# Relational graph layers: the edge norm looked up per edge, or multiplied in per type and node after the sums

### What does this kernel compute?

```python
def _rgcn_layer(x, src, dst, et, Wr, Wroot, b):
    xW = jnp.einsum('nd,rdh->rnh', x, Wr)
    m = xW[et, src]
    seg = dst * R + et
    counts = segment_sum(ones, seg, num_segments=N * R)
    norm = 1.0 / jnp.maximum(counts, 1.0)
    m = m * norm[seg][:, None]
    agg = segment_sum(m, dst, num_segments=N)
    return agg + x @ Wroot + b
```

### What does the change do?

The one-hot is no longer multiplied with a norm. Instead the 16 x 12 norms of each chunk's node range are stored to a table in DRAM (by SyncE, two groups ahead, in layer 0), and in every layer they are read back for each group, 1,920 bytes repeated to each of 64 partitions, twice (one half of the types for each half of the partitions). The step that takes the sums out of PSUM moves from ScalarE to VectorE and multiplies by them. The look-up for each edge is gone. The spread one-hot has 5 buffers, not 3.

```diff
-                            if look and not (last and s + 2 >= SLOTS):
-                                turn_types(pe, n + 2, ss, ii)
                             sums(i, s)
-                            if look and not (last and s + 2 >= SLOTS):
-                                look_up(pe, n + 2, ss, ii)
...
+                    def store_norms(i, s):
+                        n = i * SLOTS + s
+                        for c in range(C):
+                            node = sp.value_load(chunk_base[0:1, bass.ds(n * C + c, 1)], min_val=0, max_val=NP - 1)
+                            sp.dma_start(norms_table[bass.ds(n, 1), :, c * CW:(c + 1) * CW].rearrange("o r n -> (o r) n"),
+                                         cnt[:, bass.ds(node, CW)]).then_inc(norms_out[s], 16)
+
+                    def fetch_norms(i, s):
+                        n = i * SLOTS + s
+                        if fill:
+                            sp.wait_ge(norms_out[s], i * (16 * C) + 16 * C)
+                            nc.sync.sem_inc(sp_go, 1)
+                        at_least(sp, sums_ready, n - SLOTS + 1)
+                        nc.sync.sem_inc(sp_go, 1)
+                        for h in range(2):
+                            r = slice(h * (R // 2), (h + 1) * (R // 2))
+                            frm = norms_table[bass.ds(n, 1), r, :] if first_round else norms_round[r, :].unsqueeze(0)
+                            sp.dma_start(norm_in[h * D:(h + 1) * D, s].rearrange("p r c n -> p r (c n)"),
+                                         frm.to_broadcast([D, R // 2, U])).then_inc(norms_in[s], 16)
...
                         for s in range(SLOTS):
+                            if fill and not (last and s + AHEAD >= SLOTS):
+                                store_norms(*step(i, s, AHEAD))
                             if not first:
                                 sp.wait_ge(gathered[s], i * (16 * C))
                             sp.dma_start(idx_ring[:, s, :], idx[:, columns(i, s)]).then_inc(idx_ready[s], 16)
+                            fetch_norms(i, s)
...
-                    def keep_sums(i, s):
-                        n = i * SLOTS + s
-                        act.wait_ge(sums_made, n + 1)
-                        at_least(act, nodes_made, n - 1)
-                        at = sums_bank[s] * BANK
-                        nc.scalar.copy(sums_sb[:, TRIPLE[s]].rearrange("p r c n -> p c r n"),
-                                       ps[:, at:at + C * HALF].rearrange("p (c r n) -> p c r n", c=C, n=CW)
-                                       ).then_inc(sums_ready, 1)
...
                             ins = nc.vector.tensor_scalar(hot[:, TRIPLE[s], c, :], iota[:, 1:2 * HALF + 1], key[:, k],
-                                                          norm[:, k], ALU.is_equal, ALU.mult)
+                                                          None, ALU.is_equal)
...
+                    def norm_sums(i, s):
+                        n = i * SLOTS + s
+                        at = sums_bank[s] * BANK
+                        dve.wait_ge(sums_made, n + 1)
+                        dve.wait_ge(norms_in[s], i * 32 + 32)
+                        at_least(dve, nodes_made, n - 1)
+                        nc.vector.tensor_tensor(sums_sb[:, TRIPLE[s]], ps[:, at:at + C * HALF].rearrange(
+                            "p (c r n) -> p r c n", c=C, n=CW), norm_in[:, s], ALU.mult).then_inc(sums_ready, 1)
...
-                        at_least(dve, window_made, n - 1)
-                        nc.vector.tensor_scalar(spread[:, TRIPLE[s], :], iota[0:U, 0:W], shift[:, bass.ds(n, 1)], None,
+                        at_least(dve, window_made, n - SLOTS + 1)
+                        nc.vector.tensor_scalar(spread[:, s, :], iota[0:U, 0:W], shift[:, bass.ds(n, 1)], None,
...
                             if not (last and s + 1 >= SLOTS):
-                                ii, ss = step(i, s, 1)
-                                if look:
-                                    norm_of_group(dve, n + 1, ss, ii)
-                                make_hot(ii, ss)
+                                make_hot(*step(i, s, 1))
                             make_spread(i, s)
                             if not (first and s < 1) and (count or rank):
                                 take_buckets(*step(i, s, -1))
                             if not (last and s + 1 >= SLOTS) and (count or rank):
                                 make_buckets(*step(i, s, 1))
+                            norm_sums(i, s)
                             if not (first and s < 2):
                                 add_window(*step(i, s, -2))
```

More of the change, by code:

```diff
@@ L41 @@
 RING = 3 * C * 3 * HALF
-SIDE = 3 * C * W + GE
+SIDE = C * BK + 3 * C * BK // 2 + 1
+AHEAD = 2
 assert NSG % SITER == 0 and BK * C <= BANK and BK <= P and P * C >= NG
@@ L79, in gnn_program @@
     shift_main = nc.dram_tensor("shift_main", (U, NG), F32, kind="Internal").ap()
+    norms_table = nc.dram_tensor("norms_table", (NG, R, U), F32, kind="Internal").ap()
+    norms_round = nc.dram_tensor("norms_round", (R, U), F32, kind="Internal").ap()
     base_main = nc.dram_tensor("base_main", (1, NG), I32, kind="Internal").ap()
@@ L90, in sem @@
             return ctx.enter_context(nc.semaphore(name))
-        wide = sb("wide", [P, NP])
+        wide = sb("wide", [P, NP + CW])
         cnt = wide[0:R, :]
-        agg = wide[D:2 * D, :]
+        agg = wide[D:2 * D, 0:NP]
         xn = sb("xn", [P, TILES, D])
@@ L99, in gnn_program @@
         etf = sb("etf", [P, NK])
-        norm = sb("norm", [P, NK])
+        norm_all = sb("norm", [P, max(NK, SLOTS * C * HALF)])
+        norm = norm_all[:, 0:NK]
+        norm_in = norm_all[:, 0:SLOTS * C * HALF].rearrange("p (s r c n) -> p s r c n", s=SLOTS, r=R // 2, c=C)
+        chunk_base = etf[0:1, :].bitcast(I32)
         key = sb("key", [P, NK])
@@ L123, in gnn_program @@
         ones_b = sb("ones_b", [P, P], BF16)
-        ident_b = sb("ident_b", [P, P], BF16)
         before_b = sb("before_b", [P, P], BF16)
@@ L161, in gnn_program @@
         at += PAIRS * P
-        assert at <= RING and RING + SIDE + 3 * W <= TILES * D
+        assert at <= RING and RING + SIDE + SLOTS * W <= TILES * D
         nodes_sb = sb("nodes_sb", [U, 3, D])
-        spread = x_rows[0:U, RING + SIDE:RING + SIDE + 3 * W].rearrange("u (b w) -> u b w", b=3)
+        spread = x_rows[0:U, RING + SIDE:RING + SIDE + SLOTS * W].rearrange("u (b w) -> u b w", b=SLOTS)
         side = x_rows[:, RING:RING + SIDE]
-        onehot = side[:, 0:3 * C * W].rearrange("p (b c w) -> p b c w", b=3, c=C)
-        types_t = side[:, 3 * C * W:SIDE]
         place = side[:, 0:C * BK].rearrange("p (c b) -> p c b", c=C)
@@ L178, in gnn_program @@
         types_b = sb("types_b", [P, SLOTS, C, R], BF16)
-        norm_add = sb("norm_add", [P, C])
         hi_i = sb("hi_i", [P, C], I32)
@@ L214, in gnn_program @@
         pe_go = psem("pe_go")
+        sp_go = psem("sp_go")
         hot_ready = psem("hot_ready")
@@ L224, in gnn_program @@
         types_ready = psem("types_ready")
-        types_turned = psem("types_turned")
-        types_t_ready = psem("types_t_ready")
-        norms_made = psem("norms_made")
+        norms_out = [psem(f"norms_out{s}") for s in range(SLOTS)]
+        norms_in = [psem(f"norms_in{s}") for s in range(SLOTS)]
         onehot_made = psem("onehot_made")
-        norm_step = psem("norm_step")
         hi_made = psem("hi_made")
@@ L335, in _ @@
                 nc.vector.tensor_scalar(ident[:, :], iota[:, 0:P], part[:, 0:1], None, ALU.is_equal)
-                nc.vector.tensor_scalar(ident_b[:, :], iota[:, 0:P], part[:, 0:1], None, ALU.is_equal)
                 nc.vector.tensor_scalar(before[:, :], iota[:, 0:P], part[:, 0:1], None, ALU.is_gt)
@@ L473, in _ @@
                 link(dve, nc.vector.tensor_scalar(tmp_i, idx[:, :], 1, None, ALU.bitwise_and))
-                link(dve, nc.vector.tensor_scalar(key[:, :], tmp_i, float(HALF - CW // 2), 1.0, ALU.mult, ALU.add))
-                link(dve, nc.vector.scalar_tensor_tensor(key[:, :], etf[:, :], float(CW // 2), key[:, :], ALU.mult, ALU.add))
+                link(dve, nc.vector.tensor_scalar(key[:, :], tmp_i, R / 2 - 0.5, None, ALU.mult))
+                link(dve, nc.vector.scalar_tensor_tensor(etf[:, :], etf[:, :], 0.5, key[:, :], ALU.mult, ALU.add))
+                link(dve, nc.vector.tensor_scalar(key[:, :], etf[:, :], float(CW), 1.0, ALU.mult, ALU.add))
                 nc.vector.tensor_scalar(idx[:, :], idx[:, :], 4, None, ALU.logical_shift_right).then_inc(counted, 1)
@@ L502, in _ @@
                 nc.vector.tensor_copy(miss_i[:, :], ps[0:1, 2 * BANK:2 * BANK + 1])
-                nc.vector.memset(norm[:, :], 0.0)
             @block.sync
@@ L578, in gnn_program @@
         blocks = bucketed.rearrange("(b r) f -> b (r f)", r=ZR)
[L581 to L646, removed]
@@ L648, in layer_pass @@
+        NODES, WINDOW, RANKS, COUNTS = 2, 3, 6, 7
         def layer_pass(layer, first_round):
```

(50 more changed lines are left out.)

### What does the profiler show before the change?

The page is one execution under the profiler, slowest core; times in us unless marked ns, Lnnn a source line. Parts: engine busy times, 40 slices in busy tenths (PEclk is TensorE's granted clock), DMA queues, the critical chain, the costliest instruction groups (busy, mean ns, idle before and its releaser), DMA issues. The chain is left out here.

```text
span 23961.0 us, 383475 instructions
## 1 busy us (share of the span) xinstructions
PE 14144.9 (59%) x112674; PEld 11788.6 (49%) x112675; DVE 9771.0 (41%) x27990; ACT 2782.0 (12%) x6312; POOL 12075.9 (50%) x12517
## 2 busy tenths in 40 slices
PE   3378888888864444444446666666644555555576
PEld 1167777777744444444435555555533333443455
DVE  5644444444433333333346666666611111111256
ACT  0011111111110000000000000000011111111100
POOL 0055555555545555555546666666455555555300
PEclk5555555555556666666667777777666666666799
DMA  1000000000010000010021111111122222222233
GB/s 34 0 18 19 19 19 19 19 19 19 19 22 20 20 20 20 20 20 20 20 73 21 21 21 21 21 21 21 24 64 64 65 65 65 65 65 65 72 90 81
DMA packets 1690225, 834.23 MB, mean 35 GB/s; under 512 B 1182464, under 2 KB 1487488, under 8 KB 1687549
## 3 DMA queue, kind: packets, MB, share of 16 engines
q1 hardware_dynamic: 1288859, 404.89, 7.4%
q0 software_dynamic: 401280, 428.31, 7.4%
HBM read 664.94 MB, written 160.65 MB: 34 GB/s over the span
## 5 line engine op out<-in xcount | busy, mean ns | idle before, releaser
L690 POOL DMA_INDIRECT rows<-h_table,idx_ring x9375 | 9027.4, 963 | 8016.1 <-issue 3207.4
L955 POOL DMA_INDIRECT bucketed<-xn,slot_ring x3125 | 3037.8, 972 | 2264.2 <-DVE xn L1068 1352.2
L706 PE MATMUL ps<-xn,rows 128*64 128x96 f32 x37500 | 3313.7, 357 | 189.6 <-DMA rows<-h_table,idx_ring 151.6
L822 DVE TENSOR_SCALAR xn<-iota,shift 60x64 f32<-60x64 f32 x1875 | 491.3, 262 | 6908.2 <-issue 2481.2
L716 PE MATMUL ps<-wpair,xn 128*60 128x64 f32 x30000 | 3182.5, 288 | 39.0 <-issue 38.0
L815 DVE TENSOR_SCALAR xn<-iota,key,norm 128x192 f32<-128x192 f32 x9375 | 2989.2, 385 | 404.7 <-remote 174.5
L716 PEld LDWEIGHTS ps<-wpair,xn 128*60 128x60 f32 x30000 | 3022.9, 198 | 113.2 <-issue 39.5
L706 PEld LDWEIGHTS ps<-xn,rows 128*64 128x64 f32 x37500 | 2798.2, 215 | 503.2 <-issue 347.3
L743 PE MATMUL ps<-xn,ones_b 128*128 128x98 bf16 x6250 | 694.1, 266 | 2712.7 <-issue 1445.7
L779 ACT COPY xn<-ps 128x480 f32<-128x480 f32 x1875 | 1048.3, 559 | 8560.3 <-PE ps L706 5958.1
L743 PEld LDWEIGHTS ps<-xn,ones_b 128*128 128x128 bf16 x6250 | 506.6, 131 | 2801.1 <-issue 2793.1
(11 more groups left out here) (207 smaller groups left out, 14479.5 us busy)
## 6 DMA issues: line engine op xcount, KB each, us to landing
rows<-h_table,idx_ring POOLq DMA_INDIRECT x9375
loc_or_attr<-bucketed SPq DMA_DIRECT2D x723, 162.5 KB, 2.2
loc_or_attr<-in_edge_attr_dram SPq DMA_DIRECT2D x625, 160.0 KB
xn<-in_dst_dram SPq DMA_DIRECT2D x625, 96.0 KB
bucketed<-xn,slot_ring POOLq DMA_INDIRECT x3125
xn<-in_dst_dram SPq DMA_DIRECT2D x625, 64.0 KB
idx_ring<-idx SPq DMA_DIRECT2D x1875, 2.5 KB
loc_or_attr<-wxh_table SPq DMA_DIRECT2D x1250, 16.0 KB
```

The costliest lines, as they stand in the source:

```text
L690: nc.gpsimd.indirect_dma_start(out=rows[:, s, c, :], out_offset=None, in_=htab, in_offset=bass.IndirectOffsetOnAxis(ap=idx_ring[:, s, c:c ...
L706: ins = nc.tensor.matmul(ps[h * D:(h + 1) * D, at:at + HALF], rows[:, s, c, :], hot[:, TRIPLE[s], c, h * HALF:(h + 1) * HALF], start=True, ...
L822: nc.vector.tensor_scalar(spread[:, TRIPLE[s], :], iota[0:U, 0:W], shift[:, bass.ds(n, 1)], None, ALU.is_equal).then_inc(spread_ready, 1)
L955: nc.gpsimd.indirect_dma_start(out=bucketed, in_=msgs[:, s, c, :], in_offset=None, out_offset=bass.IndirectOffsetOnAxis(ap=slot_ring[:, s, ...
```

### What were the times without the change?

| what | before |
|---|---|
| median of 3 runs | 23999.26 us |
| profiled execution / its span | 23962.76 us / 23961.0 us |
| PE busy | 14144.9 us (59%) |
| PE weight load busy | 11788.6 us (49%) |
| DVE busy | 9771.0 us (41%) |
| ACT busy | 2782.0 us (12%) |
| POOL busy | 12075.9 us (50%) |
| mean TensorE clock granted | 0.641 |
| DMA packets, bytes | 1690225, 834.23 MB |

### Faster or slower?

Change in run time: +1.7%.

The changed kernel takes 24410.37 us (median of 8, 24404.35 to 24462.22) against 24007.93 us (8 runs, 23978.01 to 24028.35): ratio 1.0172, 95% interval 1.0161 to 1.0183. It is slower by 402 us, 1.7%, and lies above the range of the prediction.

A forecast was written before the change was run, and what follows sets the result against it. The prediction took layer 0 as bound by TensorE and its hand-overs with VectorE, then by gathers. From 24,000 us it took 375 for layer 0 and 60 for layer 2, giving about 23,560 us, between 22,900 and 24,300.

The forecast's parts named there:

- The look-up leaves layer 0 and TensorE no longer sets the pace: Layer 0: the change removes the look-up's 3.1 us a group of TensorE busy time, so TensorE stops setting the pace.
- the 8.2 to 8.3 forecast: Layer 0: pace in us a group after the change, down from 8.85, set by the gathers and their hand-overs.
- the 375 forecast: Layer 0: us saved in all, as 0.6 us a group over 625 groups.
- The 1.7 us of idle time: Layer 0: TensorE idles this long before each turn of the types, which VectorE frees only after its spread and window steps.
- Layer 0 falls to what holds layer 1: Layer 0: falls to the pace of the gathers and their hand-overs, 8.2 to 8.3 us a group, 375 us less.
- The reads of 246 KB a group hide behind the rest: New norm reads: 413 KB a group in all, below the edge-attribute pass's 527 KB at 8.19 us, so no cost expected.
- the 60 us in layer 2: Layer 2: about this much saved, from 8.00 to 7.9 us a group, as five spread buffers cut a VectorE wait.
- Layer 1 unchanged, layer 2 60 us less: Layers 1 and 2: no change in layer 1 from 8.30 us a group; layer 2 from 8.00 to 7.9.
- The strongest way to end slower: All layers: reads share DMA engines and SyncE's queue, gathers land late, 8.8 us a group, about 24,550 us; slower overall 0.23.

### Why was the prediction wrong?

The main cause of the loss is SyncE's work to issue the norm stores of layer 0: five base loads (the first node of a chunk, read into a register for the store's address) and five stores of 768 bytes for each group, in one queue with the copy of the gather indices. Without these loads and stores the kernel took 23274.8 us against 24387.0 us for the change on the same chip, and layer 0 fell from 6117 to 4927 us. That is 1190 us. SyncE's wait for the stores went with them, but the trace of the change shows no such wait.

- **The look-up leaves layer 0 and TensorE no longer sets the pace: right.** TensorE was busy 964 of 1200 us there before and 475 after. With the stores out, the layer runs at 7.86 us a group, the pace that layer 1 has with five spread buffers (7.80), and under the 8.2 to 8.3 forecast. With five spread buffers in both, layer 0 took 5306 us with the look-up and 4927 us with neither look-up nor stores: 379 us, close to the 375 forecast, though the two ran on different chips. The 1.7 us of idle time that the prediction lays to VectorE is not VectorE's by its own row, where 19.7 of 235.8 us are; the sum does not use it.
- **"Layer 0 falls to what holds layer 1", 375 us less: wrong, it took 539 us more.** This is the step that failed. The sum had a term for what leaves TensorE and VectorE and none for what SyncE has to do. An undisturbed store with its base load costs SyncE 1.2 us (a load of 267 ns, an issue of 321, five shorter steps and the gaps between the seven), and in the mean of the layer one took 1.5 us. That is 7.5 us for five; with the index copy (0.5 us), the two reads (1.1 us) and the rest SyncE needed 9.7 us for a group, and the layer ran at 9.76. In all 123 groups looked at, the first gather started some 2 us after the index copy was issued, so GpSimd gathered late, and TensorE waited for rows in 122 of them. How long one engine needs to issue a group was not worked out.
- **The reads of 246 KB a group hide behind the rest: right for the DMA engines, not for the queue.** With the reads in and the stores out, layer 0 kept 7.86 us at 53 GB/s. But with the same reads issued by ScalarE, three groups ahead, the kernel took 23878.1 us, 509 us less than the change. The Trainium skill, "Perfetto Trace Analysis", section "DMA Optimizations", says that, above all where there are loops, it may make sense to give inputs to one DMA-capable engine and outputs to another; that run agrees. With the stores on ScalarE instead, where they stood behind its copies, the kernel took 25394.9 us against 24394.8 us for the kernel before on that chip: a split by itself is no gain.
- **The five spread buffers, a part of the 60 us in layer 2: mis-sized by more than ten times.** Put into the kernel before alone, they took it from 24394.8 to 23441.2 us on one chip. Taken out of the changed kernel on the other, they cost 840 us by the medians, and in the traced execution 579 us in layer 1 alone. The prediction saw VectorE's wait for the window product in layer 2 and credited it there. In layer 1 of the kernel before VectorE waited longer at the same place, 652 of 1200 us against 333 in layer 2. The program has it wait there for the window product two groups back, and all that comes behind in its order waits with it.
- **Layer 1 unchanged, layer 2 60 us less: wrong.** Layer 1 took 259 us less, by the spread buffers. Layer 2 took 121 us more; with the reads issued by ScalarE 121 us of it were gone. In layer 2 of the changed kernel GpSimd waited for the index copy 30 times, 77 of 1200 us, and with the reads on ScalarE it did not: they had crowded SyncE's index copies there too.
- **The strongest way to end slower, "all three layers go to 8.8 us" by shared DMA engines and a shared queue:** half of its mechanism (SyncE's queue) was the true one, but it named the reads and not the stores, and spread the loss over three layers, when layer 0 had most of it. That its time, 24,550 us, was near is luck: from 8.30 and 8.00 us to 8.8 is 1.3 us x 625, so by its own paces the sum is about 24,780 us.

So the 400 us are a difference of two parts. On one chip, the norm path alone (three spread buffers) is 25227.2 - 23986.8 = 1240 us slower than before, and the five buffers give 840 us back. Whether the norm path without the cost of its stores would beat the kernel before with five buffers is not shown: the two were not run on one chip.

What stays open: what holds layer 1 at 7.7 to 8.0 us in the kernels with five spread buffers (with the stores on ScalarE its stretch ran at 8.7). TensorE has gaps there in the midst of its products that no wait explains (236 to 355 us of 1200), in the three of these kernels looked at, with and without the norm reads. Also open is why many of SyncE's steps take some 0.7 us. They matter: undisturbed, a group would need some 8.2 us of SyncE (an estimate: five stores of 1.2 us and 2.2 us for the rest), and it needed 9.7; issued by ScalarE the same load and store took 1.14 us in the mean. And open is how the loss in layer 0 splits between base loads and stores: with the loads kept and the stores out it ran at 8.72 us, but on another chip.

### What carries over to other kernels?

Small DMAs with addresses in registers are paid for by the engine that issues them: count the loads, register steps, issues and the gaps between them for one turn of its loop, and compare the sum with the turn, as for any other engine, above all where that queue also feeds the gathers. To see whether it does set the pace, measure from the issue of the index copy to the first gather: the same short time in every group says yes. A wait that stands early in an in-order engine delays everything behind it; before a big rewrite, give the tile that it waits for more buffers and time that alone. And when a change has two parts, time each by itself: here the small part was worth 840 us and hid two thirds of what the large one lost.

### What did the runs show of the hardware that was not expected?

- The two chips of the experiments ran the same kernel before at 24394.75 and 23986.77 us, 1.7% apart, each within 0.4% of itself. A comparison across them would be off by as much as the effect studied.
- TensorE's clock in layer 0 was granted at 0.50 of full speed (its lower level, 1.2 GHz) when the engine was busy 964 of 1200 us, and at 0.59 on average when it was busy 475 of 1200 us. Less work did not lower the clock.
- SyncE issued a store of 16 x 12 numbers in 321 ns (median), a copy of 2.5 KB in 541 ns and a read of 120 KB in 477 ns: the time of the issue did not follow the bytes.
- The same seven steps of a base load and its store took 1.53 us in the mean on SyncE (1.48 in the run without the reads, on the other chip) and 1.14 us on ScalarE on that other chip. On SyncE single steps were stretched to some 0.7 us without a wait: 459 steps of 0.6 us or more in 1200 us of layer 0 of the change, 113 in the run with neither base loads nor stores.
